# The last tile of an attention and mixture-of-experts kernel: its gathers, adds and squares taken by quarters, and the order of its last steps

**Profile.** One profiled execution on the slowest core, in us unless ns is written; L12 is line 12 of the kernel. 1 busy time (PEld: TensorE's weight loads), 2 busy tenths in 40 slices (PEclk: granted clock), 3 DMA queues, 4 the chain that ended last, 5 costly groups with the idle time before them and its releaser, 6 DMA issues.

```text
span 898.4 us, 20858 instructions
## 1 busy us (share of the span) xinstructions
PE 746.3 (83%) x6172; PEld 607.1 (68%) x6172; DVE 600.2 (67%) x1782; ACT 432.5 (48%) x1063; POOL 530.1 (59%) x594
## 2 busy tenths in 40 slices
PE   1375776779898999888989999899999999999930
PEld 1144363649686877768777979697869888878830
DVE  2486998889688796977797868797987541212221
ACT  3545665245545465463636455555554453344420
POOL 4175566366464557676645666766556475446773
PEclk9978896979999999998999999999999999999975
DMA  6634435044534437253424354434135564546541
GB/s 180 198 96 140 129 123 193 20 148 133 183 92 132 119 113 200 71 154 95 136 96 125 99 142 85 126 93 122 61 103 142 131 154 111 130 104 145 132 124 41
DMA packets 168638, 110.56 MB, mean 123 GB/s; under 512 B 95939, under 2 KB 140107, under 8 KB 168534
## 3 DMA queue, kind: packets, MB, share of 16 engines
q1 hardware_dynamic: 132694, 76.69, 29.7%
q0 software_dynamic: 8192, 16.79, 7.5%
q10 hardware_dynamic: 27648, 15.74, 6.2%
HBM read 24.22 MB, written 65.01 MB: 99 GB/s over the span
## 4 chain that ended last, share of the span: by engine, by line
PE 55%; DVE 18%; issue 7%; POOL 7%; ACT 5%; ACTq 3%; DMA 3%; SPq 2%; POOLq 0%; DVEq 0%
PE bank L1230 54%; POOL yg L605 4%; ACTq L747 2%; DVE prod L910 2%; DVE y L920 2%; DMA yg<-in_L_ffn_bfc 2%; DVE grs L947 1%; DVE gsq L942 1%; POOL rows L588 1%; ACT ob L754 1%; DVE y L953 1%; DVE gtm L945 1%; DVE y L919 1%; PE bank L1279 1%; DVE state L900 1%
## 5 line engine op out<-in xcount | busy, mean ns | idle before, releaser
L1230 PE MATMUL bank<-wexp,hid 128*128 (+1 forms) x1920 | 261.1, 279 | 1.8 <-ACT yw L732 1.0
L1230 PEld LDWEIGHTS bank<-wexp,hid 128*128 128x128 f32 x1920 | 241.6, 192 | 12.7 <-issue 4.1
L726 ACT ACTIVATE hid<-bank 128x512 f32<-128x512 f32 x240 | 141.7, 594 | 178.5 <-PE bank L1230 151.3
L1230 PE MATMUL bank<-kv,toep 128*128 128x256 f32 x512 | 144.6, 408 | 27.2 <-DVE prod L910 11.4
L1230 PE MATMUL bank<-xX,wexp 128*128 128x128 f16 x2112 | 153.1, 220 | 4.2 <-issue 1.9
L588 POOL DMA_INDIRECT rows<-xhl,slots x128 | 127.4, 996 | 37.0 <-issue 37.0
L605 POOL DMA_INDIRECT yg<-rows,slots x128 | 124.0, 969 | 37.7 <-issue 36.6
L564 POOL TENSOR_TENSOR kv<-rkv 128x512 f32<-128x512 f32 x128 | 137.2, 1088 | 10.2 <-PE bank L1230 10.1
L1230 PEld LDWEIGHTS bank<-xX,wexp 128*128 x2112 | 126.6, 98 | 18.1 <-issue 6.7
L1230 PEld LDWEIGHTS bank<-kv,toep 128*128 128x128 f32 x512 | 92.7, 199 | 45.3 <-issue 25.0
L910 DVE TENSOR_TENSOR prod<-bank,rkv 128x512 f32<-128x512 f32 x128 | 86.9, 679 | 8.3 <-PE bank L1230 8.1
(11 more groups left out here) (184 smaller groups left out, 1106.9 us busy)
## 6 DMA issues: line engine op xcount, KB each, us to landing
rows<-zeros SPq DMA_DIRECT2D x140, 256.0 KB, 3.4
rows<-yw ACTq DMA_DIRECT2D x176, 64.0 KB
shared<-yw ACTq DMA_DIRECT2D x16, 256.0 KB
acc<-shared SPq DMA_DIRECT2D x16, 256.0 KB
out<-ob SPq DMA_DIRECT2D x16, 256.0 KB
xres<-in_L_attn_x SPq DMA_DIRECT2D x7, 512.0 KB, 7.1
xX<-rows SPq DMA_TRANSPOSE x176
yg<-in_L_ffn_Wfc SPq DMA_DIRECT2D x8, 256.0 KB, 2.7
```

Of the source, the lines that this page charges most:

```text
L726: act.activation(hid[:, n % 2, j, :], bkF[j % 2][:, :], ACT.Gelu_apprx_tanh, scale=FC_DESCALE)\
L1230: return pe.matmul(o, lhsT, rhs, start=start, stop=stop, **k)
```

**Old kernel.**

- time, median of 3 runs: 898.05 us (896.23 to 902.44)
- the profiled execution, its own time: 900.18 us
- span of its trace: 898.4 us
- PE busy: 746.3 us (83%)
- DVE busy: 600.2 us (67%)
- ACT busy: 432.5 us (48%)
- POOL busy: 530.1 us (59%)
- mean granted TensorE clock: 0.942 of full speed
- gathers, `yg<-rows,slots`, POOL: x128, mean 969 ns

**Task.**

```python
gate = gate.at[arange(N)[:, None], topk_i].add(topk_p)
routed = zeros_like(xf)
for e in range(N_EXPERTS):
    h = new_gelu(xf @ Wfc[e] + bfc[e]) @ Wproj[e] + bproj[e]
    routed = routed + h * gate[:, e:e + 1]
return (shared + routed).reshape(Bb, Tt, C)
...
x = x + _layernorm(_L0_ffn_ref(_layernorm(x), ...))
```

**Modification.** For the last tile alone (`u == TILES - 1`) the gathers are issued in pairs that make a quarter whole, (0, 4), (1, 5), (2, 6), (3, 7) in place of (0, 1), (2, 3), (4, 5), (6, 7), and each pair has a semaphore of its own. Its adds go quarter by quarter, each behind the semaphore of its pair, and each square waits for its own quarter alone. In the tables root and output of tile 14 go from slots 351 and 352 to slot 354, behind the last gathers, and the adds of tile 15 from slot 356 to slot 353. The order on VectorE is thus the adds of tile 15 and then the output of tile 14.

```diff
--- before.py
+++ after.py
@@ -135,6 +135,13 @@
         put(GATH_AT, z, (u, i))
     for table, z in zip((ACC_AT, COMB_AT, FSQ_AT, FRS_AT, OUT_AT), before):
         put(table, z, u)
+    if u == TILES - 1:
+
+        for table in (FRS_AT, OUT_AT):
+            z = next(z for z in table if u - 1 in table[z])
+            table[z].remove(u - 1)
+            put(table, max(z, gathers[-1] + 1), u - 1)
+        COMB_AT[gathers[-1]], COMB_AT[before[1]] = [u], []
 SLOTS = range(0, max(OUT_AT) + 2)
 
 
@@ -291,7 +298,7 @@
             "a_int a_kv a_toep a_prod a_red a_y "
             "g_sq g_n g_yn b_ynT b_zT b_zz b_o b_osq b_ove b_ors b_x1 b_xst b_xmv b_xve b_xrs b_nmr "
             "b_xn2 b_xh b_xl b_xT0 b_xT1 b_lg r_n b_th b_rk b_cnt t_n disp0 disp1 u_in0 u_in1 u_in2 "
-            "b_fc b_h b_proj y_ev y_st0 y_st1 c_acc0 c_acc1 c_in0 c_in1 c_n f_sq f_ve f_rs f_ob").split()}
+            "b_fc b_h b_proj y_ev y_st0 y_st1 c_acc0 c_acc1 c_in0 c_in1 c_q0 c_q1 c_q2 c_q3 c_n f_sq f_ve f_rs f_ob").split()}
 
         def tile_of(res, t):
             return res[:, t * TOK:(t + 1) * TOK]
@@ -601,11 +608,14 @@
                     if u < 2:
                         pool.wait_ge(s["w_lo"], EXP)
                         pool.wait_ge(s["w_pr"], J * EXP)
-                for i in range(2 * part, 2 * part + 2):
+
+                ends = u == TILES - 1
+                for i in (part, Q + part) if ends else range(2 * part, 2 * part + 2):
                     pool.indirect_dma_start(
                         out=yg[u % 2][:, P * i:P * (i + 1)], out_offset=None, in_=rows_of[g],
                         in_offset=bass.IndirectOffsetOnAxis(
-                            ap=slots[:, 2 * Q * u + i:2 * Q * u + i + 1], axis=0)).then_inc(s[f"c_in{u % 2}"], 16)
+                            ap=slots[:, 2 * Q * u + i:2 * Q * u + i + 1], axis=0))\
+                        .then_inc(s[f"c_q{part}" if ends else f"c_in{u % 2}"], 16)
 
             for z in SLOTS:
                 t = tile_at(z, Z_RSTD)
@@ -749,8 +759,11 @@
             def f_sq(u):
                 past(act, "f_ve", u)
                 past_tile(act, "out_done", u - 2, 16)
-                act.wait_ge(s["c_n"], 2 * Q * (u + 1))
-                for q in range(Q):
+                if u < TILES - 1:
+                    act.wait_ge(s["c_n"], 2 * Q * (u + 1))
+                for q in range(Q):
+                    if u == TILES - 1:
+                        act.wait_ge(s["c_n"], 2 * Q * u + 2 * (q + 1))
                     act.activation(ob[u % 2][:, qs(q)], acc[u % 2][:, qs(q)], ACT.Square, scale=C ** -0.5,
                                    accum_out=fss[:, q:q + 1]).then_inc(s["f_sq"], 1)
 
@@ -1090,17 +1103,27 @@
 
 
 
+            def add_share(u, k, q):
+                a = acc[u % 2][:, qs(q)]
+                dve.scalar_tensor_tensor(out=a, in0=yg[u % 2][:, (Q * k + q) * P:(Q * k + q + 1) * P],
+                                         scalar=gk[:, 2 * Q * u + Q * k + q:2 * Q * u + Q * k + q + 1], in1=a,
+                                         op0=ALU.mult, op1=ALU.add).then_inc(s["c_n"], 1)
+
             def combine(u):
+                past_tile(dve, "c_acc", u, 16)
+                if u == TILES - 1:
+                    for q in range(Q):
+                        dve.wait_ge(s[f"c_q{q}"], 16 * 2)
+                        add_share(u, 0, q)
+                        dve.wait_ge(s["c_n"], 2 * Q * u + 2 * q + 1)
+                        add_share(u, 1, q)
+                    return
                 past_tile(dve, "c_in", u, 16 * 2 * Q)
-                past_tile(dve, "c_acc", u, 16)
                 for k in range(2):
                     for q in range(Q):
-                        a = acc[u % 2][:, qs(q)]
                         if k:
                             dve.wait_ge(s["c_n"], 2 * Q * u + q + 1)
-                        dve.scalar_tensor_tensor(out=a, in0=yg[u % 2][:, (Q * k + q) * P:(Q * k + q + 1) * P],
-                                                 scalar=gk[:, 2 * Q * u + Q * k + q:2 * Q * u + Q * k + q + 1], in1=a,
-                                                 op0=ALU.mult, op1=ALU.add).then_inc(s["c_n"], 1)
+                        add_share(u, k, q)
 
             def f_out(u):
                 dve.wait_ge(s["f_rs"], u + 1)
```

**Outcome.** Faster: a run takes 0.65% less time than it did.

In 20 runs of each, side by side, the changed kernel took 894.58 us and the kernel before 900.62 us (medians). The ratio is 0.9935, with a 95% interval of 0.9915 to 0.9956: 0.65% faster, or 5.9 us of 900.62, and the interval runs from 4.0 to 7.7 us. One of the 20 runs of the changed kernel (904.98 us) fell in a slower state, and the ratio leaves it out. The others still spread from 887.56 to 900.53 us, far wider than the effect, so what changed in the kernel's end is read from the traces, and the medians say only that nothing else took it back.

What follows compares the result with a forecast made beforehand. From 870 us on the kernel was taken as one chain through the last tile's gathers, adds, squares, root, output and store. Savings of 3.65 + 1.75 = 5.4 us from 898.05 gave likeliest 892.7 us, range 889.0 to 896.5.

Steps and rivals of the forecast that it cites:

- Gathers without a stop: GpSimd, last tile: its eight gathers run without a stop, the last starting at 879.7 instead of 883.38, 3.65 us earlier.
- The landing moves with the issue: Last gather of the last tile: same 2.47 us to the end of its wait, so data there at 882.2.
- The feared case: Last tile's transfers queue, data come at 885.9 as before, time ends at about 899 us; no chance of its own given.
- Quarters: Last tile, landing to root: two adds and one square left behind the last landing, about 2.0 us, 1.75 us saved.
- The output pass in the way: VectorE: the last tile's root waits for the output pass of the tile ahead, 1.14 us, which hides the square.
- The sum: Whole kernel end: 3.65 + 1.75 = 5.4 us saved, 0.6% of 898.05.
- the two terms: Kernel end: last tile's gathers issued without a stop, 3.65 us, and landing to root shortened, 1.75 us.
- The end: Root, output and store of the last tile stay as they are; last output pass starts 1.34 us after the root.
- the first square of the last tile: ScalarE: last tile's squares wait for the first step of the tile ahead's root, at about 881; that still fits.

**Why the prediction was right.**

The main cause: from the first gather of the last tile on, the kernel was one chain without slack, and the change shortened it in two places. GpSimd now issues the last tile's eight gathers without stopping for the root of the tile ahead, so the last one starts 3.67 us sooner (8.93 us after the first, before 12.60); and of the adds and squares only a quarter is left behind the last landing (the moment from which VectorE can use the data), so that the root follows it after 1.87 us in place of 3.75. The tail, from the first of these gathers to the end, fell from 27.62 to 22.13 us, by 5.49; the kernel's time fell by 0.65% (ratio 0.9935, 0.9915 to 0.9956), 5.9 us of 900.62.

- **Gathers without a stop.** Forecast: the last gather starts 3.65 us earlier, from the step of 1.25 us at which gathers ran elsewhere (its own start times, 883.38 and 879.7, give 3.68); measured 3.67. With that part alone, the root and output of the tile ahead put behind the gathers and everything of the last tile left in one piece, the tail was 24.09 us, 3.53 less than before. The pause had been 2.25 us of waiting and the root's own time on GpSimd: with the root put behind the fourth of the eight gathers, where it waits for nothing, the last gather still came 1.57 us later than in the changed kernel.
- **The landing moves with the issue.** Forecast: the same 2.47 us. Measured: 2.51 on the chain of waits. The feared case, that gathers sent without a pause queue up and land no sooner, did not come. The trace of the kernel before already spoke against it: there the last six gathers (876.93 to 883.38) were issued without a pause, and the last landed 2.47 us after its start. The Trainium skill, page "DMA: Bandwidth & Descriptors", section "Anatomy of one DMA — SWDGE (gpsimd) path", gives a fit of about 2.0 us plus bytes / 436e3 for a transfer issued from GpSimd; as an estimate by that page, 64 KB would take 2.15 us, most of it a fixed cost that scales with nothing. The measured figure is the one to go by: in six traces the gap between the last gather's start and the adds that need it lay between 2.49 and 2.67 us, 0.3 to 0.5 us above that estimate, whether there was a pause ahead of the third gather, ahead of the fifth or none. How it scales with size no run here shows.
- **Quarters.** Forecast: from landing to root about 2.0 us in place of 3.75, so 1.75 saved (the parts named, 0.7 for two adds, 1.14 for the output pass and 0.1 for the hand-over, make 1.94 and 1.81); measured 1.87 and 1.88, in parts 0.65, 1.13 and 0.09. With the quarters alone, in the old order, it took 1.34 us.
- **The output pass in the way.** Forecast: the last root waits not for the last square but for the output pass of the tile ahead, queued behind the last adds on VectorE. The trace names that pass as the releaser, and with a buffer of its own for the last tile's root, so that it need not wait for that pass, the root came 1.26 us after the last adds began and not 1.87, and the tail was 0.48 us shorter. That is why the parts don't add up: 3.53 and 2.27 us alone make 5.80, together they gave 5.49. The pass costs 0.53 us (1.87 against the 1.34 of the quarters alone); the other stretches happen to differ by about 0.2 us the other way. With the new order alone this pass lies beside four squares and is free; with quarters there is only one square left to hide it.
- **The sum.** Forecast 5.4 us, measured 5.49 in the tail. Without rounding the two terms make 3.68 + 1.81 = 5.49; that this agrees to the hundredth is luck, as single stretches vary by up to 0.18 us from trace to trace. The time of 892.7 us was counted from 898.05, the median of three runs before. Twenty runs put the median of before at 900.62, from which the same sum gives 895.2, against 894.58 measured: what parts 892.7 from 894.58 is the starting value and not a term of the sum, and the interval of the measured gain, 4.0 to 7.7 us, is too wide to check the terms one by one.
- **The end.** Forecast: root, output and store of the last tile stay as they are. From the start of the last root to the last output pass it took 1.32 us (before 1.34), and from the end of that pass to the end of the span 6.33 (before 6.30), although the store of the tile ahead is now issued at 883.95, close ahead of the last one, where before it went at 877.93.

One point was tighter than it looks: the first square of the last tile waited until 880.85, for the first step of the root of the tile ahead (forecast: about 881). With the last landing at 882.11, three squares just fitted, and ScalarE then stood idle for 1.08 us ahead of the fourth (882.91). That root stands right behind the last gather and moves with it, so faster issue would not make this wait count. As an estimate from these rows, the data would have to come over 1.08 us sooner after the last gather's start before it held up the fourth square; and the last root did not wait for that square, which ended 0.69 us ahead of it.

**What to carry to other kernels.**

At the end of a kernel, where nothing else is left to overlap, look for the engine whose instructions all lie on the last chain, and move everything off its queue that only an earlier tile needs: its waits and its own work both count in full. Then let each step behind the last transfer wait for its own part of the data, so that one part's work and not the whole is left. After both, look again at what releases each step: work that was moved may hold the chain through a small buffer that two tiles share, and the two gains are then less than their sum.

**What the runs showed of the hardware.**

- A gather of the last tile takes GpSimd 0.94 to 0.97 us (twice 1.05, right behind the first after a root) and 0.30 us of gap, and the first after a root 1.11 us; the last one's data are usable 2.5 to 2.7 us after its start, so that, as an estimate, about two are in flight when they are issued one behind another. The Trainium skill, page "Perfetto Trace Analysis", section "DMA Instruction — SWDGE (GPSIMD)", says that the end of such an instruction in a profile is the end of descriptor generation and not of the data's movement. The rows agree that the data come later: the gather at 879.60 ends at 880.54 as an instruction, and its data release VectorE at 882.11.
- The first pair of adds of tile 15 stood until 875.97 for the load of the shared result, which SyncE had issued at 872.17: 3.8 us for 256 KB, beside gathers. It cost nothing here, as the last pair sets the end.
- From the end of the last output pass to the end of the span it took 6.29 to 6.36 us in all six traces, whatever stood ahead; the last 256 KB store lies in there, and none of the runs touched it.
- The stretch ahead of the tail, which no edit touched, ended at 869.95 to 873.85 us in the six traces. An effect of half a microsecond is seen in a stretch cut from the trace (those that an edit should leave alone came out alike within 0.18 us), and not in the times of single runs.
